# One VectorE maximum over two PSUM banks for a step's second query tile

**Profile.** One profiled execution on the slowest core, in us unless ns is written; L12 is line 12 of the kernel. 1 busy time (PEld: TensorE's weight loads), 2 busy tenths in 40 slices (PEclk: granted clock), 3 DMA queues, 4 the chain that ended last, 5 costly groups with the idle time before them and its releaser, 6 DMA issues.

```text
span 330.6 us, 5315 instructions
## 1 busy us (share of the span) xinstructions
PE 318.2 (96%) x1896; PEld 244.1 (74%) x1896; DVE 207.3 (63%) x386; ACT 150.0 (45%) x283; POOL 133.1 (40%) x99
## 2 busy tenths in 40 slices
PE   8999999999999969999999999999999999999991
PEld 4876766667666647777788888888888888888891
DVE  6748794765878853869987353535353535366675
ACT  5841265655776848552354523433233322143232
POOL 9767532322457965985130714431443130000000
PEclk9999999999999999999999999999999999999997
DMA  7499326033375572001031222022201000000111
GB/s 222 141 276 320 108 72 212 28 123 145 107 242 182 165 235 95 32 35 63 0 133 59 95 97 95 7 88 95 95 25 71 1 0 0 2 32 32 65 63 64
DMA packets 19278, 32.44 MB, mean 98 GB/s; under 512 B 4408, under 2 KB 6200, under 8 KB 19256
## 3 DMA queue, kind: packets, MB, share of 16 engines
q1 hardware_dynamic: 15864, 25.34, 23.1%
q10 hardware_dynamic: 3392, 6.82, 6.5%
HBM read 17.04 MB, written 2.18 MB: 58 GB/s over the span
## 4 chain that ended last, share of the span: by engine, by line
PE 86%; DMA 4%; SPq 4%; DVE 2%; ACT 2%; issue 1%; POOL 0%; DVEq 0%; ACTq 0%; POOLq 0%
PE bank L538 85%; SPq L291 2%; DMA QT<-max_rows 2%; DMA QT<-first_lo 2%; SPq L404 1%; PE bank L722 1%; ACT x1T_hi L912 1%; PE bank L650 1%; DVE stats L1249 0%; DVE y L1247 0%; ACT first_hi L854 0%; SPq L312 0%; DVE mag L1195 0%; DVE q_int L1244 0%; ACT sign L1010 0%
## 5 line engine op out<-in xcount | busy, mean ns | idle before, releaser
L538 PE MATMUL bank<-x1T_hi,gate_up_hi 128*128 128x512 f32 x176 | 68.7, 390 | 0.0
L538 PE MATMUL bank<-x1T_hi,gate_up_lo 128*128 128x512 f32 x176 | 68.5, 389 | 0.0
L538 PE MATMUL bank<-x1T_lo,gate_up_hi 128*128 128x512 f32 x176 | 68.5, 389 | 0.0
L872 ACT ACTIVATE probs<-bank 128x512 f32<-128x512 f32 x96 | 50.4, 598 | 28.9 <-PE bank L538 28.9
L474 POOL TENSOR_SCALAR_AFFINE_SELECT probs<-probs 128x1024 f32<-128x1024 f32 x32 | 35.9, 1123 | 45.8 <-ACT probs L872 45.8
L496 POOL TENSOR_TENSOR gate_up_lo<-gate_up_raw,gate_up_hi 128x1024 fp32r<-128x1024 f32 x11 | 27.2, 2475 | 64.6 <-ACT gate_up_hi L899 64.6
L1206 DVE TENSOR_TENSOR val<-silu_g,bank 128x512 f32<-128x512 f32 x22 | 15.1, 687 | 55.5 <-PE bank L538 54.4
L1083 DVE TENSOR_REDUCE neg_max<-bank 128x2 f32<-128x512 f32 x64 | 40.9, 679 | 0.0
L980 ACT ACTIVATE sign<-val 128x512 bf16<-128x512 f32 x22 | 13.9, 632 | 57.9 <-DVE val L1206 57.9
L538 PE MATMUL bank<-KT,QT 128*128 128x512 f32 (+1 forms) x128 | 38.7, 408 | 0.0
L538 PEld LDWEIGHTS bank<-x1T_hi,gate_up_lo 128*128 128x128 f32 x176 | 33.0, 188 | 6.9
(11 more groups left out here) (106 smaller groups left out, 515.6 us busy)
## 6 DMA issues: line engine op xcount, KB each, us to landing
gate_up_raw<-w_gate_up SPq DMA_DIRECT2D x9, 512.0 KB, 3.3
QT<-chunk_hi SPq DMA_DIRECT2D x10, 256.0 KB
w_down_raw<-w_down SPq DMA_DIRECT2D x9, 256.0 KB, 3.6
x<-x_tok ACTq DMA_DIRECT2D x4, 512.0 KB, 3.7
out<-y SPq DMA_DIRECT2D x8, 256.0 KB, 2.0
o_raw<-o_cols SPq DMA_DIRECT2D x15, 128.0 KB
wqkv_raw<-w_qkv SPq DMA_DIRECT2D x8, 192.0 KB, 3.5
QT<-chunk_lo SPq DMA_DIRECT2D x5, 256.0 KB
```

The source lines that it names most:

```text
L538: return nc.tensor.matmul(out, lhsT, rhs, start=start, stop=stop, skip_group_check=shared)
L872: nc.scalar.activation(dst, src, ACT.Exp, scale=SCALE).then_inc(exp_done, 1)
```

**Starting point.**

- median of 3 runs: 331.23 us (329.8 to 331.86)
- the profiled execution's own time: 332.31 us
- its span in the profile: 330.6 us
- TensorE busy: 318.2 us, 96% of the span
- VectorE busy: 207.3 us, 63%
- ScalarE busy: 150.0 us, 45%
- GpSimd busy: 133.1 us, 40%

**Task.**

```python
q = (x @ Wq + bq)...; k = (x @ Wk + bk)...; v = (x @ Wv + bv)...
scores = einsum('bhqd,bhkd->bhqk', q, repeat(k, 4)) / sqrt(16) + causal_mask
out = einsum('bhqk,bhkd->bhqd', softmax(scores), repeat(v, 4)) @ Wo + bo
x = layernorm(x + out)
gate, up = (x / 128) @ w_gate.T, (x / 128) @ w_up.T         # 1376 inner channels
inter_q = trunc(clip(silu(gate) * up * 128, -128, 127)).astype(int8)
x = layernorm(x + trunc(clip(inter_q @ w_down.T * 128, -128, 127)))
```

**Change tried.** Banks 1 and 2 become two halves of one PSUM tensor, so that one instruction can read both. `maxima1` waits until the scores of both banks are done, and takes the maxima of all 1,024 columns (2 banks x 2 heads x 256 keys) in one instruction, which raises `max1` by 2. What TensorE computes, and the counts it waits for, are as before: bank 1 waits for 2s - 1, bank 2 for 2s.

```diff
-        bank = [ctx.enter_context(nc.psum_tensor(f"bank{i}", [P, BANK], F32)) for i in range(8)]
+        bank0 = ctx.enter_context(nc.psum_tensor("bank0", [P, BANK], F32))
+        banks12 = ctx.enter_context(nc.psum_tensor("banks12", [P, 2 * BANK], F32))
+        bank = [bank0, banks12[:, 0:BANK], banks12[:, BANK:2 * BANK]]
+        bank += [ctx.enter_context(nc.psum_tensor(f"bank{i}", [P, BANK], F32)) for i in range(3, 8)]
...
             def maxima1(s):
                 u, gi, b = s // UNIT % 2, s // 2 % 2, s % 2
-                for c in range(2):
-                    dst = neg_max[:, u, 1, :].rearrange("p (a i c b) -> p i c b a", a=2, i=2, c=2)[:, gi, c, b]
-                    dve.wait_ge(s1_done, 2 * s + c + 1)
-                    nc.vector.tensor_reduce(dst, bank[1 + c][:, :].rearrange("p (a k) -> p a k", a=2),
-                                            AX.X, ALU.max, negate=True).then_inc(max1, 1)
+                dst = neg_max[:, u, 1, :].rearrange("p (a i c b) -> p i b c a", a=2, i=2, c=2)[:, gi, b]
+                dve.wait_ge(s1_done, 2 * s + 2)
+                nc.vector.tensor_reduce(dst, banks12[:, :].rearrange("p (c a k) -> p c a k", c=2, a=2),
+                                        AX.X, ALU.max, negate=True).then_inc(max1, 2)
```

**Effect.** New time over old: 1.0103, so slower.

| | before | after |
|---|---|---|
| median of 13 runs each | 330.87 us (329.8 to 335.81) | 334.36 us (333.22 to 336.98) |
| ratio after / before | | 1.0103, 95% interval 1.007 to 1.0135 |
| profiled execution's own time | 332.31 us | 334.36 us |
| its span | 330.6 us | 332.6 us |

The change costs 3.5 us by the medians, 1.0%. The profiled execution of before is 1.4 us above its kernel's median, so the two traces show only 2.0 us of it.

What follows compares the result with a forecast made beforehand. TensorE was taken to set the pace where the change acts. At most 1.0 us lost in four crowded turns, less shorter VectorE work and absorption by DMA waits, gave net +0.3 us: 331.5 us, range 330.0 to 333.3.

Steps and rivals of the forecast that it cites:

- TensorE sets the pace, VectorE is ahead: Where the change acts, TensorE is the limit; VectorE's first maximum of each step sat idle 22.3 us in total for scores.
- The instruction's own length: One maximum of 1,024 columns takes 1.20 us, 0.08 us less per step, 2.6 us of VectorE time over 32 steps.
- The later start: In the quiet turn the wide maximum may begin some 0.1 us later and end at about the same time, 87.0 us.
- quiet turn: Turn whose pair of maxima begins at 85.71 us; about 0.7 us of slack remains before TensorE's product writes bank 1.
- The size of one stall: In a crowded turn bank 1's product waits too, and bank 2's follows one product, some 0.25 us, later.
- The number of stalls: Late release of bank 1 costs time only in crowded turns: four places, 1.0 us lost at most.
- With four such places: Four waits of TensorE's loads for the second tile's maxima, priced at 0.25 us each, 1.0 us lost at most.
- The crowded turn that it did price: At 107.45 us: second maximum ends at 108.13, TensorE writes bank 2 at 108.18; bank 2's product would come some 0.25 us later.
- The strongest way to slower: Bank 1's late release stalls half of 32 steps by 0.25 us, 4 us, giving 335.2 us; slower by over 1%: chance 0.08.
- Given back elsewhere: Of the 1.0 us, 0.08 us each of shorter VectorE work comes back; later DMA waits absorb some.

Runs made afterwards that it cites:

- late start alone: Against the kernel before: two maxima kept, only VectorE's wait ahead of the first raised to the scores of both banks; 333.32 us, ratio 1.0028 (0.9996 to 1.0059).

**Why the forecast of no change was wrong.**

**What was forecast.** 331.5 us, 330.0 to 333.3, with 8 chances in 100 for slower by over 1%. Measured: 334.36 us against 330.87, 1.0% slower, outside the range.

**Main cause.** The change cost 1.0% because bank 1 is released late. One instruction over two banks releases both when it ends, so TensorE gets bank 1 about half an instruction later than before. In eleven turns of the trace TensorE came for bank 1 in just that time, and its weight loads stood 3.6 us where they had stood 0.7. Raising only the count that TensorE awaits ahead of bank 1, with the two maxima of 512 columns left as they were, made the kernel slower by a ratio of 1.0106 (1.0047 to 1.0164). The full change measured 1.0103 (1.007 to 1.0135). Two maxima on the joined tensor measured 0.9998 (0.9964 to 1.0033), so the layout has no cost that shows.

**TensorE sets the pace, VectorE is ahead: right, but it was an average.** Before the change VectorE sat idle for 22.3 us ahead of the first tile's maxima. That is no reserve in the turns that matter: it is idle ahead of the scores, and late behind every split (the splitting of four steps' transposed maxima, 0.86 us on VectorE every fourth turn).

**The instruction's own length: right.** Forecast 1.20 us for 1,024 columns, measured 1.219; forecast 2.6 us of VectorE time saved, 1.9 us in the groups' busy time (40.9 to 39.0 us). The saving is not seen in the total; the forecast had counted on almost none of it. The Trainium skill's page "Advanced Engine Details and Errata", section "TRN2 Errata", recommends large tiles of 512 or 1024 elements and names reading several PSUM banks with one instruction as a way round the bubble between instructions. The trace agrees that a pair gets shorter, 1.28 to 1.22 us.

**The later start: right that it costs little, and itself sized too small.** The forecast let the wide maximum of its quiet turn begin some 0.1 us later, with 0.7 us to spare before TensorE's product for bank 1. In the changed kernel's trace it began at 87.90 us, 0.26 us later once the 1.93 us are taken off by which that whole turn runs later, and had 0.55 us to spare (end at 89.13, product at 89.68). In ten turns VectorE waited 3.7 us for the second bank's scores. With this late start alone the ratio was 1.0028 (0.9996 to 1.0059), and in its trace no stall stands behind a split and the steps do not fall further and further behind. A small cost of its own, up to 0.6%, is not excluded.

**The size of one stall: right.** About 0.25 us was forecast; in six of the seven turns behind a split 0.24 to 0.26 us was measured. In turn 5 it was 0.43, and in the four crowded early turns 0.17 to 0.89 us.

**The number of stalls: wrong, and this is the step that failed.** "With four such places" took the four waits for the second tile's maxima in the old trace as all the places that the late release could reach. A wait shows a turn that is already too tight. It doesn't show one that is just met. Four counts of 0.25 us gave at most 1.0 us. Eleven waits came, with 3.6 us: four in crowded early turns, and seven in turns right behind a split of the maxima, where VectorE comes to the second tile's maxima only after the 0.86 us of splitting. None of those seven had waited before. In the old trace one of them has the second maximum end at 90.85 us and bank 2's product start at 90.91. Bank 1's product had run ahead of that. The forecast looked at the quiet kind of turn, found 0.7 us of slack, and did not look at one behind a split. The crowded turn that it did price, where bank 2's product started at 108.18 us right behind its maximum, has no such wait in the changed kernel's trace, nor in that with two maxima on the joined tensor or that with the late start alone. Of these traces it was crowded only in the old one, where VectorE came to that stretch late from a product that had waited for a DMA.

**The strongest way to slower was the true one in kind.** It was stated as stalls of 0.25 us in half of the 32 steps, with 335.2 us, and given too small a chance. The trace has eleven, not sixteen, and they are unequal, so that 335.2 comes near 334.36 is in part luck. Four waits of the old trace had been taken as evidence against it.

**Given back elsewhere: partly.** By turn 30 of 32 the changed kernel is 2.4 us late, and 1.3 us of that is taken up in its trace by a DMA wait that was there before. The medians, 3.5 us apart, suggest that this relief is not to be had in every execution, which is not shown. Putting the wide maximum ahead of the split removed all seven regular stalls, and the time stayed at a ratio of 1.0109, and in its trace TensorE waited 3.9 us for the rows of maxima.

**Left open.** A wide maximum without the late release wasn't tried: it needs another pair of banks, and all eight are in use. How the 3.5 us divide between the early and the regular stalls in an average execution is not measured either; in the one trace the kernel was 0.52 us behind the old one at turn 8, after most of the early stalls, and 2.33 at turn 22.

**What to carry to other kernels.**

Joining two instructions joins their releases. Price it by asking, for each turn, when the other engine comes back for the part that used to be free first, and compare the end of the old second half with the start of the old first use. A list of waits gives only the turns that are already late, so look at one turn of every kind, above all one behind a side task that delays the engine, for deadlines that are met by less than the delay. The Trainium skill's page "Perfetto Trace Analysis", section "Optimizing Tensor Performance", has matmul groups rotate through PSUM banks so that reading one overlaps the writing of the next. Here one instruction over two banks made two of them act as one, and TensorE's waits for the reader went from four (0.7 us) to eleven (3.6 us).

**What the runs showed of the hardware.**

One VectorE maximum may read two neighbouring PSUM banks: it took 1,219 ns for 1,024 columns, against 679 ns for 512, so the second bank cost 540 ns, where as an instruction of its own it added 0.60 us (a pair took 1.28). And a saving of 1.9 us on an engine that was busy for 63% of the span went with a loss of 3.5 us, while raising the count that TensorE awaits ahead of bank 1 by one, with no instruction of an engine changed, cost as much within its interval (ratio 1.0106, 1.0047 to 1.0164).
